# A recommendation tower on one core: where the one-hot look-ups, the clearing of operands and the eviction of F stand, and how the tiles are transposed

### What does this kernel compute?

```python
def _cin_layer(x_prev, x0, W, b):
    return jnp.einsum('bik,bjk,hij->bhk', x_prev, x0, W) + b[None, :, None]

e = jnp.stack([tbl_0[ids[:, 0]], ..., tbl_25[ids[:, 25]]], axis=1)   # 512 x 26 x 32
x1 = _cin_layer(e, e, W1, b1)            # W1: 128 x 26 x 26
x2 = _cin_layer(x1, e, W2, b2)           # W2: 128 x 128 x 26
z = jnp.sum(jnp.concatenate([x1, x2], axis=1), axis=-1)               # 512 x 256
h = jnp.concatenate([z, dense_ctx], axis=1)                           # 512 x 272
h = jnp.maximum(h @ W_top1 + b_top1, 0.0)                             # 512 x 512
h = jnp.maximum(h @ W_top2 + b_top2, 0.0)                             # 512 x 256
y = h @ W_top3                                                        # 512 x 1
```

### What does the change do?

- Both `e_diag` buffers have memory of their own, and are cleared and given their ones by VectorE at the start, instead of the first by ScalarE at the start and the second by VectorE after the folding of F.
- The id splitting comes first on VectorE; all four `spread_over` run on PE before the transposes of W2, and all four one-hot operands are made then, in four buffers. `look_up` 0 runs before F, 1 within it, 2 and 3 after it, none between the turns. `table` moves to memory that `wt2` takes over later.
- F is evicted two slices at a time where the layout allows it (15 evictions for 26 slices), from two pairs of PSUM banks; the copies of z1's weights move.
- In tile 0 VectorE chooses, transposes and multiplies before and within the folding of F in another order.
- ScalarE alone copies the nine banks of `WT`.
- For tiles 1 to 3 VectorE transposes a group of fields and multiplies it, then the next, instead of five transposes and then all products. ScalarE's order in those tiles is as before.
- The dense part of h1 of tile t+1 is multiplied between `h2_sums` and `y_sums` of tile t; dense_rows is loaded by the SyncE queue.

```diff
-        e_diag = [sb("e_diag", [P, STEPS, QUADS, COLS])[:, :, :, :],
-                  region1[:, STEPS * PAIRS:STEPS * PAIRS + DIAG].rearrange(
-                      "p (s q j) -> p s q j", j=COLS, q=QUADS)]
+        e_diag = [sb(f"e_diag{n}", [P, STEPS, QUADS, COLS])[:, :, :, :] for n in (0, 1)]
...
@@ -138,12 +134,8 @@
         region3 = sb("region3", [P, 2 * SLOTS * P])
         w2T = region3[:, 0:FIELDS * P].rearrange("p (j h) -> p j h", h=P)
         T = region3[:, :].rearrange("p (i s n) -> p i s n", i=2, n=P)
-        upper = SLOTS * P
-        table = region3[:, upper:upper + NL * 2 * WAYS * EMB].rearrange("p (i g c) -> p i g c", i=NL, g=2)
-        upper += NL * 2 * WAYS * EMB
-        hot = region3[:, upper:upper + 2 * 2 * NL * P].rearrange("p (b g n) -> p b g n", b=2, g=2)
-        upper += 2 * 2 * NL * P
-        chosen = region3[:, upper:upper + NL * WAYS * EMB].rearrange("p (i c k) -> p i c k", i=NL, c=WAYS)
+        hot = region3[:, SLOTS * P:SLOTS * P + TILES * 2 * NL * P].rearrange("p (t g n) -> p t g n", t=TILES, g=2)
+        chosen = sb("chosen", [P, NL, WAYS, EMB])
...
+
+        region5 = sb("region5", [P, TOP1 // P * TOP2])
+        table = region5[:, 0:NL * 2 * WAYS * EMB].rearrange("p (i g c) -> p i g c", i=NL, g=2)
+        wt2 = region5[:, :].rearrange("p (c n) -> p c n", n=TOP2)
...
+        p_t1, p_zh = ps_two("p_t1"), ps_two("p_zh")
+        p_t = [[ps("p_t00"), ps("p_t01")], [p_t1[:, 0, :], p_t1[:, 1, :]]]
+        p_z2, p_h1, p_x, p_w = p_zh[:, 0, :], p_zh[:, 1, :], ps("p_x"), ps("p_w")
         p_w2 = [p_t[0][0], p_t[0][1], p_w, p_x]
-        p_f = [p_t[1][0], p_t[1][1], p_z2, p_h1]
+        p_f = [p_t1, p_zh]
         p_wt = [p_w, p_x]
-        p_over, p_rows = [p_t[0][0], p_w, p_x, p_w], [p_t[0][1], p_z2, p_h1, p_z2]
+        p_over, p_rows = p_t[1] + [p_z2, p_h1], [p_x, p_w, p_z2, p_h1]
...
+
+        SLICES = [(25, 26), (23, 25), (21, 23), (19, 21), (17, 19), (15, 17), (14, 15), (13, 14), (11, 13),
+                  (9, 11), (8, 9), (6, 8), (4, 6), (2, 4), (0, 2)]
+
...
+            sp.dma_start(dense_rows[:, :, :], dense.rearrange("(p t) d -> p t d", t=TILES)).then_inc(dense_in, 16)
...
+            sp.wait_ge(look_done, TILES)
+            sp.dma_start(wt2[:, :, :], Wt2.rearrange("(c p) n -> p c n", p=P)).then_inc(top_in, 16)
...
-            act.dma_start(dense_rows[:, :, :], dense.rearrange("(p t) d -> p t d", t=TILES)).then_inc(dense_in, 16)
-
-
-            act.wait_ge(constants, 2)
-            nc.scalar.copy(e_diag[0][:, :, :, :].rearrange("p s q j -> p (s q j)"),
-                           zero_one[:, 0:1].to_broadcast([P, DIAG])).then_inc(diag0_zero, 1)
-            nc.scalar.copy(pairs[0][:, :, 0], zero_one[:, 1:2].to_broadcast([P, STEPS]))
-            act.wait_ge(diag0_zero, 1)
-            for q in range(QUADS):
-                part = slice(q * EMB, (q + 1) * EMB)
-                last = nc.scalar.copy(e_diag[0][part, :, q, 0:COLS:COLS - 1],
-                                      zero_one[part, 1:2].unsqueeze(2).to_broadcast([EMB, STEPS, 2]))
-            last.then_inc(static_ready[0], 1)
...
+            act.wait_ge(wsym_zero, 1)
+            act.wait_ge(s_ready, 1)
+            for part, (c0, c1) in enumerate(MIX):
+                nc.scalar.copy(
+                    wsym[:, Z1_MIX + part, 0:(c1 - c0) * A].rearrange("p (a c) -> p a c", c=c1 - c0),
+                    S[:, XU:SQ].rearrange("p (u a) -> p a u", a=A)[:, :, c0 - A:c1 - A])
+            nc.scalar.copy(wsym[:, Z1_MIX + 1, MIX_ROWS[1] - MID:MIX_ROWS[1]], S[:, MM:XU]).then_inc(wsym_z1, 1)
...
-
-            def save_f(j):
-
-                bank = p_f[f_count(j + 1) % 4]
-                act.wait_ge(f_done, f_count(j))
-                own = BB0 if j < A else ROWS0 if j < TOP else HIGH
-                nc.scalar.copy(wsym[:, slot(j), 0:own], bank[:, 0:own])
-                if j >= CUT:
-                    (_, _, s, half), = mid_cols(j, j + 1)
-                    nc.scalar.copy(wsym[:, s, half:half + MID], bank[:, MM:XU])
-                if j >= A:
-
-                    nc.scalar.copy(wsym[:, slot(0):slot(A), bb_row(j)], bank[:, XU + (j - A) * A:XU + (j - A + 1) * A])
-                c0, c1 = (KEPT if j < A else XU), (FW if j >= TOP else FW0)
-                nc.scalar.copy(F[:, j, c0 - KEPT:c1 - KEPT], bank[:, c0:c1]).then_inc(f_saved, 1)
-
-            for j in reversed(range(FIELDS)):
-                save_f(j)
-                if j == 20:
-                    z1_weights()
-                if j == 11:
+            def save_dense():
+                act.wait_ge(dense_t, 1)
+                nc.scalar.copy(denseT[0:DENSE, :, :, :],
+                               p_t[0][0][0:DENSE, :].rearrange("d (t q s) -> d t s q", t=TILES, q=QUADS)
+                               ).then_inc(dense_saved, 1)
+
+            def save_f(n):
+
+                j0, j1 = SLICES[n]
+
+                banks = p_f[n % 2][:, 0:j1 - j0, :]
+                act.wait_ge(f_done, n + 1)
+                own = BB0 if j0 < A else ROWS0 if j0 < TOP else HIGH
+                for j in reversed(range(j0, j1)):
+                    bank = p_f[n % 2][:, j1 - 1 - j, :]
+                    if j >= A:
+
+                        nc.scalar.copy(wsym[:, slot(0):slot(A), bb_row(j)], bank[:, XU + (j - A) * A:XU + (j - A + 1) * A])
+                back = slice(slot(j1) - 1, slot(j0) - 1, -1)
+                nc.scalar.copy(wsym[:, back, 0:own], banks[:, :, 0:own])
+                if j0 >= CUT:
+                    (_, _, s, half), = mid_cols(j0, j1)
+                    nc.scalar.copy(wsym[:, s + j1 - j0 - 1:s - 1:-1, half:half + MID], banks[:, :, MM:XU])
+                c0, c1 = (KEPT if j0 < A else XU), (FW if j0 >= TOP else FW0)
+                nc.scalar.copy(F[:, j0:j1, c0 - KEPT:c1 - KEPT][:, ::-1, :], banks[:, :, c0:c1]).then_inc(f_saved, 1)
+
+            save_f(0)
+            save_dense()
+            for n in range(1, len(SLICES)):
+                save_f(n)
+                if n == 3:
+                    act.wait_ge(s_ready_dve, 1)
+                    nc.scalar.copy(wsym[:, Z1_ONE, 1:ROWS0], S[:, 1:ROWS0]).then_inc(wsym_z1, 1)
+                if n == 4:
                     spread(0, 0)
-                if j == 6:
+                if n == 6:
                     spread(0, 1)
-                if j == 2:
+                if n == 10:
                     spread(0, 2)
             spread(0, 3)
...
-            for i in range(0, WT_BANKS, 2):
+            for i in range(WT_BANKS):
                 n = min(4, WSLOTS - 4 * i)
                 act.wait_ge(wt_done, i + 1)
                 nc.scalar.copy(WT[0:ROWS0, 4 * i:4 * i + n, :],
-                               p_wt[0][0:ROWS0, 0:n * P].rearrange("p (s h) -> p s h", h=P)).then_inc(wt_saved[0], 1)
+                               p_wt[i % 2][0:ROWS0, 0:n * P].rearrange("p (s h) -> p s h", h=P)).then_inc(wt_saved, 1)
             for t in range(1, TILES):
                 for g in range(NG - 1):
...
+            def diag_static(n):
+
+                nc.vector.memset(e_diag[n][:, :, :, :], 0.0).then_inc(diag_zero[n], 1)
+                dve.wait_ge(diag_zero[n], 1)
+                for q in range(QUADS):
+                    last = nc.vector.memset(e_diag[n][q * EMB:(q + 1) * EMB, :, q, 0:COLS:COLS - 1], 1.0)
+                last.then_inc(static_ready[n], 1)
+
+            def pairs_static(n):
+                nc.vector.memset(pairs[n][:, :, 0:1], 1.0).then_inc(static_ready[n], 1)
+
+            diag_static(0)
+            pairs_static(0)
...
             def one_hot(t):
 
                 dve.wait_ge(over_done, t + 1)
-                if t >= 2:
-                    dve.wait_ge(look_done, t - 1)
                 for g in (0, 1):
-                    nc.vector.tensor_scalar(hot[0:VP, t % 2, g, :], p_over[t][0:VP, 0:NL * P],
+                    nc.vector.tensor_scalar(hot[0:VP, t, g, :], p_over[t][0:VP, 0:NL * P],
                                             count[0:VP, g:g + 1], None, ALU.is_equal).then_inc(hot_ready, 1)
...
+            split_rows()
+            first_sums()
+            for t in range(TILES):
+                one_hot(t)
             first_weights()
-            split_rows()
+            diag_static(1)
...
             dve.wait_ge(wsym_zero, 1)
             dve.wait_ge(s_ready, 1)
+            choose(0)
+            rows_to_columns(0, 0)
+            rows_to_columns(0, 1)
+            products(0, 0)
             for m in reversed(range(20, FIELDS - 1)):
                 high_pairs(m)
-            one_hot(0)
+            products(0, 1)
+            group(0, 2)
             for m in reversed(range(A, 20)):
                 high_pairs(m)
-            choose(0)
-            group(0, 0)
+            group(0, 3)
+            group(0, 4)
+            choose(1)
             top_fields()
-            group(0, 1)
             top_pairs()
             middle_first()
             dve.wait_ge(high_two, NB - 1)
             own_high_rows(CUT, A)
             middle_second()
```

(130 more changed lines are left out.)

4 lines of the change are left out of this document (removed).

### What does the profiler show before the change?

The page is one execution under the profiler, slowest core; times in us unless marked ns, Lnnn a source line. Parts: engine busy times, 40 slices in busy tenths (PEclk is TensorE's granted clock), DMA queues, the critical chain, the costliest instruction groups (busy, mean ns, idle before and its releaser), DMA issues.

```text
span 175.8 us, 3281 instructions
## 1 busy us (share of the span) xinstructions
PE 141.8 (81%) x1169; PEld 128.0 (73%) x1169; DVE 100.4 (57%) x377; ACT 94.8 (54%) x330; POOL 98.1 (56%) x96
## 2 busy tenths in 40 slices
PE   0073999672079869688998999998999998999994
PEld 0073667340079869656996999997999997999993
DVE  2800048999998837348970567990557980553010
ACT  0299696994647504346954333993444993441031
POOL 2877777777887777777797777797710000000000
PEclk9997899998559978999999999999999999999999
DMA  5942710100000000111000100200100100000000
GB/s 139 357 124 31 244 17 11 17 13 11 11 11 11 17 15 13 28 25 18 11 4 15 15 15 15 42 0 11 17 7 4 26 2 0 4 0 11 20 0 0
DMA packets 7350, 5.86 MB, mean 33 GB/s; under 512 B 3473, under 2 KB 6805, under 8 KB 7206
## 3 DMA queue, kind: packets, MB, share of 16 engines
q1 hardware_dynamic: 3566, 3.31, 6.4%
q0 software_dynamic: 2816, 1.45, 5.5%
q10 hardware_dynamic: 952, 0.89, 1.7%
HBM read 5.18 MB, written 0.00 MB: 29 GB/s over the span
## 4 chain that ended last, share of the span: by engine, by line
PE 63%; DVE 19%; ACT 10%; ACTq 4%; issue 3%; DVEq 0%
PE p_z L847 17%; PE p_t L826 14%; PE p_t L834 8%; DVE region L596 6%; DVE pairs L578 5%; PE p_x L887 3%; ACTq L298 2%; PE p_t L808 2%; PE p_z L887 2%; PE p_h L780 2%; ACT e_diag L302 2%; DVE region L479 2%; DVE rows L528 2%; PE p_x L847 2%; PE p_h L854 1%
## 5 line engine op out<-in xcount | busy, mean ns | idle before, releaser
L286 POOL DMA_INDIRECT rows<-in_tbl,idx x88 | 97.2, 1105 | 29.2 <-issue 26.5
L333 ACT COPY region<-p_t 124x352 f32<-124x352 f32 x32 | 14.5, 452 | 31.9 <-PE p_t L826 31.7
L847 PE MATMUL p_z<-region 124*128 124x128 f32 x256 | 29.6, 277 | 0.0
L847 PEld LDWEIGHTS p_z<-region 124*128 124x128 f32 x256 | 28.9, 192 | 0.5
L826 PE MATMUL p_t<-e_diag,pairs 128*124 128x108 f32 x128 | 18.2, 288 | 8.8 <-ACT e_diag L325 8.8
L738 DVE COPY L<-p_t 74x208 f32<-74x208 f32 x24 | 8.9, 371 | 28.4 <-PE p_t L834 28.2
L826 PEld LDWEIGHTS p_t<-e_diag,pairs 128*124 128x124 f32 x128 | 16.4, 201 | 9.5 <-issue 9.5
L578 DVE TENSOR_TENSOR pairs<-eT 128x288 f32<-128x288 f32 (+11 forms) x62 | 17.2, 351 | 0.2
L826 PE MATMUL p_t<-region 128*124 128x108 f32 x128 | 17.1, 276 | 0.0
L578 DVE TENSOR_TENSOR region<-eT 128x288 f32<-128x288 f32 (+11 forms) x62 | 16.7, 351 | 0.0
L325 ACT COPY e_diag<-eT 32x160 f32<-32x160 f32 (+2 forms) x40 | 14.3, 358 | 4.3 <-DVE eT L561 3.9
(11 more groups left out here) (129 smaller groups left out, 237.3 us busy)
## 6 DMA issues: line engine op xcount, KB each, us to landing
region<-in_L_rec_W SPq DMA_DIRECT2D x1, 1664.0 KB, 8.1
rows<-in_tbl,idx POOLq DMA_INDIRECT x88, 2.4
wt<-in_W_top SPq DMA_DIRECT2D x2, 512.0 KB, 4.1
region<-in_tbl ACTq DMA_DIRECT2D x4, 125.0 KB
w<-in_L_rec_W ACTq DMA_DIRECT2D x1, 338.0 KB, 3.2
gmix<-L SPq DMA_DIRECT2D x4, 56.0 KB
gmix<-L SPq DMA_DIRECT2D x4, 30.0 KB
gmix<-L SPq DMA_DIRECT2D x4, 28.0 KB
```

The source lines that it names most:

```text
L286: pool.indirect_dma_start(rows[:, t, f * EMB:(f + 1) * EMB], None, tables[f], bass.IndirectOffsetOnAxis(ap=idx[:, t, f:f + 1], axis=0),).t ...
L333: nc.scalar.copy(T[0:ROWS0, t % 2, 0:LONG, cols].rearrange("p s (b q) -> p s b q", q=QUADS), sums[0:ROWS0, 0:LONG, :, :])
L847: last = nc.tensor.matmul(out, w, x, start=(n == 0), stop=(n == len(terms) - 1))
```

### How long did it take before?

| | before |
|---|---|
| time, median of 3 | 177.03 us (176.95 to 177.11) |
| the profiled execution's own time | 177.63 us |
| its span | 175.8 us |
| busy: PE, DVE, ACT, POOL | 141.8, 100.4, 94.8, 98.1 us |
| W2 is in, first transpose of it on PE | 9.43 us |
| first matmul of F | 19.62 us |
| first turn of tile 0 | 49.56 us |
| first transpose into WT | 75.08 us |
| first matmul of z of tiles 0, 1, 2, 3 | 82.67, 108.68, 134.69, 160.71 us |

### Did it help?

New time over old: 0.9272, so faster.

| | before | after |
|---|---|---|
| time, median of 10 | 177.51 us (176.91 to 178.61) | 166.27 us (163.90 to 168.56) |
| ratio | | 0.9272 (95% interval 0.923 to 0.9315) |
| the profiled execution's own time, and span | 177.63, 175.8 us | 164.54, 162.7 us |
| busy: PE, DVE, ACT, POOL | 141.8, 100.4, 94.8, 98.1 us | 140.8, 103.2, 90.2, 97.6 us |
| first matmul of F | 19.62 us | 16.75 us |

The 177.03 us further up is the median of three executions; here it is of ten. The executions of the changed kernel are spread, and the ratio leaves the five longest of the ten out; the medians alone give 0.937. The spread goes with TensorE's granted clock: spans of 162.1 us came at a mean granted clock of 0.989 of full speed, 162.6 to 164.1 us at 0.978 or 0.979, 164.8 and 165.1 us at 0.969, 165.9 to 166.7 us at 0.959.

A forecast was written before the change was run, and what follows sets the result against it. TensorE was taken to bound the tiles at 26.0 us each, its transposes into WT to end the preparation. 177.0 - 23.6 (WT earlier) + 4 (late saves of z) = 157.4 us; predicted 157.5 us, 153 to 163 us in 8 of 10 cases.

The forecast's parts named there:

- The main cause: Preparation: with one-hots, clearing and look-ups moved early, transposes into WT start at about 51.5 us, 23.6 us earlier.
- the operands of tile 0 are complete at about 38 us: Preparation: tile 0's operands complete at about 38 us, then eight turns at 1.5 us each end at about 51.
- the weights ready: VectorE in the preparation: works without much waiting after about 20 us, weights ready at about 50 to 51 us.
- The 2 us of each late z: Tiles 2 and 3: ScalarE places four groups before saving z, the fourth transpose comes late; 2 us each, 4 in all.
- group by group was read as a cost only: Tiles 2 and 3: the group order entered the sum only as added time, 4 us; tile 1, made early, escapes.
- the gathers as just in time: GpSimd's gathers, 1.25 us each, end near 123 us, just before tile 3's operands are needed.

### Why the forecast had the direction and not the size

The change makes the kernel faster, by 13.1 us of span in the two profiles (175.8 to 162.7 us) and 11.2 us in the medians (177.51 to 166.27 us). The forecast was 157.5 us, with a range up to 163, and a gain of 19.6 us. In the table each stretch is read from the two profiles, in us.

| stretch | before | after | difference | forecast |
|---|---|---|---|---|
| start to first transpose into WT | 75.08 | 55.28 | -19.8 | -23.6 |
| from there to z of tile 0 | 7.59 | 8.10 | +0.5 | 0 |
| z of tile 0 to the turns of tile 1 | 13.37 | 15.03 | +1.7 | 0 |
| turns of tile 1 to turns of tile 3 | 52.03 | 56.56 | +4.5 | +4 |
| turns of tile 3 to the end | 27.7 | 27.7 | 0 | 0 |

The measured median is 8.8 us above the forecast. The preparation accounts for 3.8 us of it, the four other stretches for 2.7 us, and the spread of the executions (the median against the profiled one) for 1.7 us; the remaining 0.6 us are differences of baseline.

**The main cause is right, and shown.** Before, 25.5 us lay between the first turn of tile 0 and the first transpose into WT, because one-hots, clearing, look-ups and choices followed each other between VectorE and TensorE there; in the changed kernel 11.4 us lie there, and the turns follow one another every 1.43 us. With only the one-hots and look-ups of tiles 1 to 3 put back in their old place the kernel took 174.4 us, and WT began at 66.59 us instead of 55.28. So 11.3 of the 19.8 us are theirs. Of the other 8.5 us, 5.8 lie in the earlier first turn (49.56 to 43.79 us with the look-ups put back). The remaining 2.7 us lie between the first turn and WT, where the kernel before cleared the second `e_diag` for 3.04 us in its chain of waits and the run with the look-ups put back does not. None of these parts was tried apart.

**The step that failed: "the operands of tile 0 are complete at about 38 us".** They were complete at 43.7 us. The forecast followed VectorE's work, and there it was nearly right: VectorE's last products for tile 0 ended at 39.3 us. It gave no length to the list of TensorE and ScalarE. F's slices take TensorE about 0.6 us each at the full clock, 26 of them some 16 us. Among them came a look-up of 1.95 us; 2.24 us of waiting while ScalarE placed the first group and evicted; and a granted clock of 0.78 and then 0.65 from 27 to 33 us, in which three slices took 3.6 us instead of 1.8. So F ran from 16.75 to 40.1 us. Two placings on ScalarE and two look-ups on TensorE came behind it, side by side, to 43.7 us. Eight turns and the step to WT took 11.4 us where the forecast left 13.5 (38 to 51.5 us), which gave back 2.1: 3.8 us of the forecast's gain were missing. Operands at 38 us would not have given all of it: VectorE had the weights ready at 52.6 us, where the forecast said 50 to 51, and WT can't begin before. It had stood idle 3.42 us before 35.48 us for a gather. Paired evictions are no part of the gain, as was tried: slice by slice, the turns began at 43.73 us and WT at 55.17 us.

**The 2 us of each late z: right.** ScalarE still placed four groups before it saved z, and the fourth transpose now comes behind three groups of products. The first matmul after z then waited 1.84 us. Group by group alone, put into the kernel before, made the stages of tiles 2 and 3 27.98 us instead of 26.01; and in the changed kernel, with z saved after two groups, the stage fell from 28.3 to 26.75 us and the kernel to 162.6 us, 3.7 us less in the medians. So the order costs about 2 us a stage, and the fix gives 1.5 to 1.6 us of them back. The stage grew by 2.25 us rather than 2.0: the dense part of the next tile, put before y, lets y's first matmul come 1.04 us after the start of h2's save instead of 0.68, and wins 0.1 us before z.

**But group by group was read as a cost only, and that was wrong.** The forecast moved the tiles 20 us earlier and noted the gathers as just in time (done near 123 us; they ended at 127.7), without asking what all-transposes-first would then do. With it the changed kernel took 174.17 us: VectorE stood idle until the last gather of each tile, then multiplied for 8.38 us without a pause, and one gather took 8.01 us in that time, which held the next tile back as well. In the changed kernel the order is worth 7.9 us in the medians, at the price of the late z.

**What sets tile 3 now.** The 88 gathers, one every 1.25 us or more, are at the edge of the path: in the changed kernel the last one starts at 126.56 us, a gather lands 2.4 us after its issue in the median, so this one at about 129.0 us (an estimate), and tile 3's last transpose starts at 129.10 us. In the run with every second bank of WT copied by VectorE, tile 2's z began 0.33 us earlier, tile 3's last transpose waited for its gather, and the time won was gone.

### What carries over to other kernels?

When a round trip between two engines stands behind the last piece of a preparation, make its inputs where both engines are waiting for a load, and then forecast the stage by every engine's whole list of work: here the matmuls of F and ScalarE's copies between them, which in the kernel before were in the chain of waits only up to 27.8 us, filled it to 43.7 us. When a stage moves earlier, ask which orders were good only because their inputs had long been there: take work in the order in which the gathers land, and save what the next matmul needs before placing what is needed later. The executions of this one kernel differ by 4.6 us of span with the granted clock, more than some of the changes tried here: judge such a kernel by several runs, and by its stages in the profile.

### What did the runs show of the hardware?

While VectorE runs many products back to back, both inputs in SBUF, one of GpSimd's indirect gathers can stand until the run is over. A gather takes 0.94 us in the trace as a rule. Under a burst of 31 products (8.38 us) with all transposes first it took 8.01 us; under the same burst in tile 1 of that kernel (69.94 to 78.31 us) one took 5.27 us, and in the kernel before one took 5.87 us under its 8.35 us burst. Each of the three ended 0.8 us after its burst (111.17, 79.13 and 119.34 us against 110.35, 78.31 and 118.52), while the first one to three gathers under a burst took 1.0 us or less. In the changed kernel, with transposes between groups of products of 2.8 us at most, the longest in the stages of tiles 2 and 3 took 1.88 us:

```profile
92.86 1.88 POOL L292 DMA_INDIRECT rows<-in_tbl,idx  x1 [0.30 <-issue]
```

In its preparation, where other operations with two inputs stand beside such a group, one still took 3.78 us. POOL's spans are rough, but the next gather starts only when the long one ends, and its rows land later. The Trainium skill, page "SBUF — State Buffer", section "SBUF: two separate sides", says that VectorE and GpSimd share a pair of ports as an exclusive lock, also for a VectorE operation with two SBUF inputs against a GpSimd operation that reads SBUF. A gather takes its indices from an SBUF tile, so the trace fits this. It shows besides that the loser can wait over many instructions and not just one: 8.01 us against 0.35 us, the mean of one product. That the order of VectorE's work brings the long gathers is shown: with all transposes first they stand in both kernels that have bursts, and in all six with groups no gather of tiles 2 and 3 took over 2 us. That the lock is the reason was not tried by itself.
